# Vision tower on one core: order of VectorE's work at the start of the attention, filler matmuls, and banks of the shared expert's output

## The edit

In image 0, the maximum of head 3 and the normalisation of head 2 are issued ahead of the low parts of pair 3, and the loop's first heads leave them out; the steps of the deviation are issued later. The last part of the weight split (the values' right half) goes into two earlier places, and the wait counts follow. The transposes of image 0's normalised tokens wait for each half by itself; two filler matmuls are taken out before them and two are put in before the first transposes of the second half's level 0. The shared expert's tiles 4 to 7 use banks 4, 5, 6, 7 in place of 6, 4, 5, 7; expert 0 begins when six of the eight additions are done, and its second hidden block waits for all eight.

```diff
-        OUT_BANK = (6, 4, 5, 7)
+        OUT_BANK = (6, 4, 5, 7, 4, 5, 6, 7)
@@ TensorE
             pe.wait_ge(units_picked, 4)
-            keep_busy(1)
+            keep_busy(3)
             pe.wait_ge(grouped_0, 2)
             turn_half(1, 0, 1)
...
             fuse(1, (2, 3))
-            keep_busy(2)
...
-                pe.wait_ge(xn_ready, b + 1)
+                pe.wait_ge(xn_ready, b)
...
-            turn_x(0)
+            for half in range(2):
+                pe.wait_ge(xn_half_ready, half + 1)
+                for c in range(KC):
+                    t = nc.tensor.transpose(bank[:, 6, c * TOK + half * P:c * TOK + (half + 1) * P], xn[:, half, c * P:(c + 1) * P], ident[:])
+            t.then_inc(xt_done, 1)
             fuse(1, (1,))
...
-                        if first:
-                            pe.wait_ge(wq_split, 4)
                         project_v(1, 0, 7)
...
-            pe.wait_ge(wq_split, 3)
+            pe.wait_ge(wq_split, 4)
             image(0, False, first=True)
...
-                    pe.wait_ge(ys_read, t - 3)
-                shared_out(t, OUT_BANK[t % 4])
+                    pe.wait_ge(ys_read, 1 + OUT_BANK.index(OUT_BANK[t]))
+                shared_out(t, OUT_BANK[t])
...
                 for m in range(FM):
+                    if m == 1 and isinstance(e, int) and e == 0:
+                        pe.wait_ge(ys_read, NT)
                     hidden(len(MSTEPS) + FM * e + m, we[:, par], m, xd_hi, xd_lo, slice(0, CAP), CAP)
...
-            pe.wait_ge(ys_read, NT)
+            pe.wait_ge(ys_read, NT - 2)
             e_pair_now = [0]
@@ VectorE
             run(moments_of(0))
+            split_wq_0(1, slice(2, 3))
             vec.wait_ge(h_in, 2)
...
             normalize(0)
+            split_wq_1(1, slice(2, 3))
             vec.wait_ge(h_in, 4)
...
             rest_k(0, 2)
-            split_wq(1, slice(2, 3))
...
+                if first:
+                    head_max(0, 3)
+                    head_norm(0, 2)
                 for hd in range(HEADS):
-                    if 0 < hd < HEADS - 2:
+                    if (1 if first else 0) < hd < HEADS - 2:
                         head_max(b, hd + 2)
-                    elif hd and not last:
+                    elif hd > 1 and not last:
                         head_max(b + 1, hd + 2 - HEADS)
...
-                    tick(2)
-                    if 0 < hd < HEADS - 1:
+                    tick(0 if first and hd < 2 else 2)
+                    if (1 if first else 0) < hd < HEADS - 1:
                         head_norm(b, hd + 1)
-                    elif hd and not last:
+                    elif hd > 1 and not last:
                         head_norm(b + 1, 0)
-                    tick(1)
+                    tick(0 if first and hd < 2 else 1)
                     if hd < 2 * AHEAD:
                         (rest_k if hd % 2 else rest_q)(b, AHEAD + hd // 2)
...
-                    tick(3 if hd < 3 else last)
+                    tick(0 if first and hd == 0 else 3 if hd < 3 else last)
```

More of the change, by code:

```diff
@@ L228, in vit_tower @@
         moments_1 = sem("moments_1")
+        xn_half_ready = sem("xn_half_ready")
         wq_hi_ready = sem("wq_hi_ready")
@@ L1534, in normalize @@
                         x = ts(xn[:, half, to], h[:, bass.ds(t, 1), cols].rearrange("p o d -> p (o d)"), m, r, ALU.subtract, ALU.mult)
-                x.then_inc(xn_ready, 1)
+                    if isinstance(b, int) and b == 0:
+                        x.then_inc(xn_half_ready, 1)
+                if not (isinstance(b, int) and b == 0):
+                    x.then_inc(xn_ready, 1)
             def rest_x(b):
@@ L1792, in _ @@
             for t in range(NT - 2):
-                add_shared(t, OUT_BANK[t % 4])
+                add_shared(t, OUT_BANK[t])
             def rest_slots(e):
```

## The computation

```python
h = tok(x)                                  # patches by Hilbert order, three levels, fused: (4, 256, 192)
# attention, 12 heads of 64
x = layernorm(h); q, k, v = x @ W_qkv.T
att = softmax(q @ k.T * 8)                  # logits are divided by 1/sqrt(64)
h = h + (att @ v) @ W_out.T
# experts: top 2 of 8 with capacity 320, and a shared expert
x = layernorm(h); w, e = top2(softmax(x @ Wr))
routed = scatter_add(w * (silu(xd @ w1) * (xd @ w3)) @ w2)   # xd: an expert's 320 tokens
h = h + routed + (silu(x @ s1) * (x @ s3)) @ s2
```

## Baseline

| | |
|---|---|
| median of 3 executions | 379.15 us (378.61, 379.15, 381.0) |
| profiled execution | 378.75 us |
| its span in the trace | 376.8 us |
| PE busy | 351.0 us, 93% |
| DVE busy | 241.1 us, 64% |
| ACT busy | 172.7 us, 46% |
| granted TensorE clock | 0.999 |
| chain that ended last | PE 81%, DVE 11%, issue 3%, ACT 2%, DMA 2%, POOL 1% |

### Profiler output for the unedited kernel

How to read it: one execution, slowest core, us unless ns; L and a number is a source line. 1 busy time by engine, 2 the same in 40 slices (tenths; PEclk the granted TensorE clock), 3 DMA queues, 4 the chain that set the end, 5 groups by cost and what they waited for, 6 DMA issues and landing times.

```text
span 376.8 us, 7404 instructions
## 1 busy us (share of the span) xinstructions
PE 351.0 (93%) x2575; PEld 300.2 (80%) x2575; DVE 241.1 (64%) x700; ACT 172.7 (46%) x463; POOL 139.8 (37%) x122
## 2 busy tenths in 40 slices
PE   0999998999999999999899999999999999999994
PEld 0667676778777877887577767999999999999984
DVE  1967799764985687567867699523456465474430
ACT  1164366885788588667634611013223332332321
POOL 7775013542561342000021055601553743735314
PEclk9999999999999999999999999999999999999999
DMA  7911900014363000000000012268518549354022
GB/s 204 306 12 14 387 2 3 0 24 143 145 201 155 0 0 0 3 1 2 0 2 1 0 57 84 84 169 350 128 32 263 186 109 291 130 160 90 7 21 26
DMA packets 14716, 35.72 MB, mean 95 GB/s; under 512 B 3488, under 2 KB 10256, under 8 KB 13408
## 3 DMA queue, kind: packets, MB, share of 16 engines
q1 hardware_dynamic: 8800, 24.93, 19.8%
q0 software_dynamic: 5888, 10.43, 11.1%
HBM read 27.63 MB, written 7.75 MB: 94 GB/s over the span
## 4 chain that ended last, share of the span: by engine, by line
PE 81%; DVE 11%; issue 3%; ACT 2%; DMA 2%; POOL 1%; SPq 0%; DVEq 0%; POOLq 0%; ACTq 0%
PE bank L552 8%; PE bank L1093 8%; PE bank L556 6%; PE bank L555 6%; PE bank L553 6%; PE bank L554 6%; PE bank L802 5%; PE bank L774 5%; PE bank L786 4%; PE bank L1006 4%; PE bank L904 4%; PE bank L1097 3%; PE bank L585 2%; DVE wins L1785 2%; DMA x<-in_x 2%
## 5 line engine op out<-in xcount | busy, mean ns | idle before, releaser
L1296 ACT ACTIVATE gate<-bank 128x320 f32<-128x320 f32 (+1 forms) x60 | 28.1, 469 | 68.2 <-PE bank L556 68.2
L1688 DVE TENSOR_TENSOR he<-gate,bank 128x320 f32<-128x320 f32 x48 | 23.4, 488 | 49.5 <-PE bank L556 49.5
L517 POOL DMA_INDIRECT out_tokens<-ye,wn x24 | 37.7, 1569 | 27.3 <-DVE ye L1825 9.5
L1214 ACT ACTIVATE prob<-bank,negmax 128x256 f32<-128x256 f32 x96 | 44.5, 473 | 4.4 <-DVE negmax L1554 4.4
L1554 DVE TENSOR_REDUCE negmax<-bank 128x2 f32<-128x512 f32 x48 | 32.8, 685 | 15.8 <-PE bank L774 15.5
L527 POOL TENSOR_SCALAR we<-raw 128x3072 fp32r<-128x3072 f32 x6 | 16.5, 2751 | 49.7 <-PE bank L556 43.5
L1093 PE MATMUL bank<-w2e,he 128*128 128x192 f32 x192 | 33.3, 330 | 0.0
L1562 DVE TENSOR_SCALAR prob<-prob,rinv 128x256 f32<-128x256 f32 x96 | 31.9, 374 | 1.7
L1093 PEld LDWEIGHTS bank<-w2e,he 128*128 128x128 f32 x192 | 31.0, 190 | 0.9
L552 PE MATMUL bank<-xd_hi,we 128*128 128x320 f32 x96 | 30.7, 320 | 0.4 <-DVE h L1758 0.4
L786 PE MATMUL bank<-ident,prob 128*128 128x128 f32 x192 | 29.1, 274 | 0.6 <-ACT prob_t L1223 0.6
(11 more groups left out here) (274 smaller groups left out, 878.8 us busy)
## 6 DMA issues: line engine op xcount, KB each, us to landing
raw<-in_w SPq DMA_DIRECT2D x8, 1536.0 KB, 7.0
w2e<-in_w SPq DMA_DIRECT2D x6, 576.0 KB, 6.4
slots_in<-empty POOLq DMA_DIRECT2D x4, 645.0 KB, 4.1
xd<-slots_in SPq DMA_DIRECT2D x8, 258.0 KB, 6.6
raw<-in_w POOLq DMA_DIRECT2D x4, 384.0 KB, 3.5
w2e<-in_wqkv SPq DMA_DIRECT2D x1, 1152.0 KB
wq_rest<-in_wqkv SPq DMA_DIRECT2D x1, 1152.0 KB
w2e<-in_w POOLq DMA_DIRECT2D x2, 576.0 KB, 5.9
```

The source lines that it names most:

```text
L517: nc.gpsimd.indirect_dma_start(out=out, out_offset=bass.IndirectOffsetOnAxis(ap=wn[0:rows, par, s, 1:2].bitcast(I32), axis=0), in_=ye[0:ro ...
L1214: last = fn(prob[:, at, half], bank[:, at, half * TOK:(half + 1) * TOK], ACT.Exp, bias=negmax[:, at, half:half + 1], accum_out=rowsum[:, a ...
```

## Forecast, written ahead of the run

Where the change acts, TensorE was taken to bound the kernel, with VectorE close behind. Gains of 1.4 us (attention) and 0.4 us (banks) made 1.8 us off 379.15, so 377.3 us, range 376.1 to 378.6.

## Timing with the edit

Faster: a run takes 0.98% less time than it did.

| | before | changed |
|---|---|---|
| median | 379.15 us (378.61 to 381.0, 5 executions) | 376.46 us (375.86 to 377.21, 5 executions) |
| ratio | | 0.9902, 95% interval 0.9875 to 0.9929 |
| profiled execution | 378.75 us | 376.95 us |
| its span | 376.8 us | 374.9 us |

The medians lie 2.69 us apart; the ratio says 3.7 us (0.0098 of 379.15), with an interval from 2.7 to 4.7 us. I had forecast 1.85 us.

A forecast was written before the change was run, and what follows sets the result against it.

The forecast's parts named there:

- The wait of 1.9 us goes: Start of image 0's head loop: pair 3's key low part ends near 57.4 us, when TensorE arrives, removing its 1.9 us wait.
- The steps return as a wait of 0.5 us for pair 4's low parts: Image 0's next two heads: ten deviation steps, about 0.2 us each, cost a new 0.5 us wait; net gain 1.4 us.
- The fillers and half-wise transposes come to nothing: At the front, before the first normalisation: moving two fillers (0.76 us) cancels out, half-wise transposes gain little; 0 us, give or take 0.4.
- The shared tiles' banks give 0.4 us: At expert 0: it no longer waits for the last addition, 0.45 us or 0.4 among the waits; 0.4 us gained.

## Afterwards

### Why the prediction had the right direction and too small a size

I had forecast 1.85 us, from 379.15 to 377.3 us (range 376.1 to 378.6); measured are a median of 376.46 us and a ratio of 0.990, which is a gain of 3.7 us, to 375.4 us. The main cause is the one I named: TensorE stood still for 1.9 us in image 0 until VectorE had made the low part of pair 3's keys, and the change takes the work ahead of that low part away. With VectorE's new order alone the kernel took 377.5 us, ratio 0.9934. The rest is a smaller gain from the banks and TensorE clock that the kernel before loses in half of its executions.

- *The wait of 1.9 us goes.* Right: from matmul to matmul the place moved by 1.94 us. Three pieces were taken from ahead of it or moved into a gap: the deviation steps, the weight split, and a head's maximum with a normalisation. Two of them were put back one at a time. With the deviation steps back ahead of the low part a wait of 1.6 us returned and the kernel took 377.9 us; with the weight split back, waits of 0.7 and 0.4 us returned and it took 378.55 us. Each alone undoes about 1.1 to 1.3 us in executions with the clock up (377.7 us with the split back, against 376.6). Putting the maximum back alone was not tried.
- *The steps return as a wait of 0.5 us for pair 4's low parts.* Too large, and in the wrong place. No such wait is in the trace. What came back is 0.31 us ten microseconds later, where TensorE catches up with VectorE: behind the steps and the normalisation of image 1 VectorE takes a head's maximum, ScalarE's exponentials wait 0.84 us for it, and TensorE's transposes wait for ScalarE's copy of the values.
- *The fillers and half-wise transposes come to nothing.* Right to within 0.05 us: +0.50 us where two fillers were added, -0.46 us where two were taken away. The price of two fillers was read too high, though: it is 0.5 us and not 0.76, which is their busy time with a modelled end.
- *The shared tiles' banks give 0.4 us.* Too small: 0.75 us from matmul to matmul, and as much in the kernel with the banks alone. I took the idle time in front of the matmul as the price. That time is counted from the modelled end of the matmul ahead, and a matmul that needs no wait starts some 0.3 us before that end.
- *All of it was read from one execution, with a granted clock of 0.999.* This is the step that failed. The sum had no term for the clock. In 32 of 62 executions of the kernel before the mean clock is 0.995 or less, and their median is 380.9 us against 379.0 us for the others. A profile of such an execution shows where it goes: 1.4 us after TensorE set in again behind the 1.9 us wait, at 60.5 us, the granted clock falls to 0.50, and at 63.9 us it is back, which costs about 1.6 us. The changed kernel has no wait there, and none of its 11 executions is below 0.997.

The terms read from the traces make 2.32 us, and the executions with the clock up agree: 379.0 against 376.6 us is 2.4 us. With half of the executions of before 1.9 us slower still, the mean gain is about 3.3 us, a ratio of 0.991, as measured twice (0.9902 and 0.9915). Of the 1.85 us that I missed by the ratio, about 0.5 us are the mis-sized terms (0.3 us come back and not 0.5, the banks give 0.75 us and not 0.4) and about 1 us the clock; the rest is within the interval.

How much of the lost clock hangs on that wait alone is not settled. With the wait kept but filled with 13 matmuls whose product nobody reads, 7 of 24 executions still lost clock, against 32 of 62: fewer, not none, and the ratios (0.9977 and 0.9986) have intervals that reach 1. No profile caught one of those 7. With VectorE's new order alone the wait is gone, and still 2 of 10 executions are at 0.994 and 0.988. With the weight split put back, 5 of 10 lost clock, and the one profiled lost it in the token stage at 41 to 45 us, behind a wait of 0.57 us that the changed kernel has as well. That the clock fell at or behind the wait is shown in one profile of the kernel before and one of the kernel with the banks alone; that the wait makes it fall is not shown, and that the change ends all falls is only what 11 executions show.

### What to carry to other kernels

A wait of TensorE between stretches of matmuls may cost more than its length: look at the granted clock of the stretch behind it, in more than one execution, and at the scatter of the times before. A kernel whose times lie in two groups (here 378.6 and 381.0 us among the first three) may have a cost that one profile does not show. To price a wait in front of a matmul, compare start to start with a matmul that follows without one; to shorten it, put the other engine's work that nobody waits for behind the piece that somebody waits for.

### What was not expected of the hardware

TensorE's clock fell beside a wait of only 1.9 us, from 1.00 to 0.50 (1.2 of 2.4 GHz), and not at a fixed place behind it. In the profile of the kernel before it fell 1.4 us after TensorE had set in again: the first matmuls behind the wait still ran 0.12 us apart, then 0.22 us apart. In the kernel with the banks alone it fell at the end of the wait, and the first matmuls behind it were already 0.22 us apart. It happened in some executions of the same kernel and not in others, and once, in the token stage, without a wait longer than 0.57 us in the 5 us ahead of it.

The Trainium skill, "TensorE: Matmul & The Clock Gate", section "HAM oscillation — how this bites in real kernels", describes TensorE waits between bursts of matmuls after which the work runs at half rate. The trace agrees in the half rate, with a clock of 0.50 from 60.5 to 63.9 us; the waits of that example are of about 3 to 5 us for DMA, while here 1.9 us for VectorE came ahead of it. The Trainium skill, on the same page, in "Part 1: The HAM clock gate (the "warmup" mystery)", says that the monitor runs freely and does not restart with the kernel, so that the place of a change of level differs from run to run; 32 of 62 executions of one kernel with lost clock fit that, but no run here shows it to be the reason.
